# The reciprocals of the softmax row sums move from SBUF to a PSUM bank

## The edit

The tile `rinv` is no longer a buffer in SBUF but the first four columns of the PSUM bank `p_pt`. The reciprocal writes there and the product reads it from there. VectorE first waits on `pt_lo`, which says that its own last read of that bank is over.

```diff
-        rinv = sb("rinv", [P, 4])
...
         p_pt, p_o, p_out, p_y = bank("p_pt"), bank("p_o"), bank("p_out"), bank("p_y")
+        rinv = p_pt[:, 0:4]
...
                     if s < T:
 
+                        dve.wait_ge(pt_lo, unit(g, s))
                         dve.wait_ge(p_exp, unit(g, s + 1))
-                        nc.vector.reciprocal(rinv[:, :], rsum[:, s % 2, :]).then_inc(p_inv, 1)
+                        nc.vector.reciprocal(rinv, rsum[:, s % 2, :]).then_inc(p_inv, 1)
                         dve.wait_ge(p_inv, unit(g, s + 1))
-                        nc.vector.tensor_tensor(pr[:, s % 2, :, :], pr[:, s % 2, :, :], over(rinv[:, :], 4, KW),
+                        nc.vector.tensor_tensor(pr[:, s % 2, :, :], pr[:, s % 2, :, :], over(rinv, 4, KW),
                                                 ALU.mult).then_inc(p_norm, 1)
```

## What the kernel has to compute

```python
s = einsum('bhgnd,bhmd->bhgnm', qg, k) * scale         # 32 query heads, 8 key heads, width 128
s = where((j <= i) & (i - j < 64), s, -inf)
p = softmax(s, axis=-1)                                # the change acts here
o = einsum('bhgnm,bhmd->bhgnd', p, v)
attn = o.reshape(B, N, 32 * 128) @ wo.T
...
_, top_idx = top_k(xn @ W_gate + b_gate, 2)
y_all = relu(einsum('bsd,edh->bseh', xn, W_e) + b_e)   # 8 experts
ffn = take_along_axis(y_all, top_idx[..., None], axis=2).mean(axis=2)
x = x + attn + ffn
```

## Where the time went without the edit

| | before |
|---|---|
| median of 3 runs | 704.79 us (704.79 to 705.60) |
| the profiled execution's own time | 703.54 us |
| its span | 701.8 us |
| TensorE matmuls busy | 678.2 us (97%) |
| TensorE weight loads busy | 577.0 us (82%) |
| VectorE busy | 475.7 us (68%) |
| ScalarE busy | 340.7 us (49%) |
| GpSimd busy | 309.9 us (44%) |
| mean granted TensorE clock | 0.992 of full speed |

### One profiled run, no edit

One profiled execution on the slowest core, in us unless ns is written; L12 is line 12 of the kernel. 1 busy time (PEld: TensorE's weight loads), 2 busy tenths in 40 slices (PEclk: granted clock), 3 DMA queues, 4 the chain that ended last, 5 costly groups with the idle time before them and its releaser, 6 DMA issues.

```text
span 701.8 us, 11244 instructions
## 1 busy us (share of the span) xinstructions
PE 678.2 (97%) x3650; PEld 577.0 (82%) x3650; DVE 475.7 (68%) x778; ACT 340.7 (49%) x888; POOL 309.9 (44%) x280
## 2 busy tenths in 40 slices
PE   6898999999999999999999999999999999999995
PEld 6677888888888888888888878888888888888884
DVE  6777876378854878357773787537884487835884
ACT  3326564366534673256532565436743466425542
POOL 6427560257522382235802566024742248224515
PEclk8999999999999999999999999999999999999999
DMA  7526534246161462534424452424616145353234
GB/s 284 202 82 191 142 85 152 55 86 194 30 181 33 98 189 51 170 67 116 127 86 120 86 152 72 150 55 86 205 21 190 33 98 178 68 152 74 44 82 173
DMA packets 42015, 81.75 MB, mean 116 GB/s; under 512 B 4496, under 2 KB 18832, under 8 KB 42000
## 3 DMA queue, kind: packets, MB, share of 16 engines
q1 hardware_dynamic: 36224, 67.14, 32.6%
q0 software_dynamic: 5776, 14.42, 10.1%
HBM read 61.36 MB, written 12.85 MB: 106 GB/s over the span
## 4 chain that ended last, share of the span: by engine, by line
PE 71%; DVE 12%; ACT 10%; issue 6%; DMA 1%; SPq 0%; ACTq 0%; DVEq 0%
PE p_item L848 30%; PE p_out L1015 13%; PE p_y L848 7%; PE p_out L1019 6%; ACT ring L558 5%; PE p_o L848 4%; DVE ring L817 4%; PE p_pt L987 4%; PE p_scores L974 3%; ACT w_e_hi L471 2%; PE p_scores L976 2%; DVE qT_lo L617 1%; ACT w_o_hi L471 1%; PE p_item L872 1%; DMA acc<-in_x 1%
## 5 line engine op out<-in xcount | busy, mean ns | idle before, releaser
L370 POOL TENSOR_TENSOR w_e_lo<-stage,w_e_hi 128x1024 fp32r<-128x1024 f32 x46 | 117.8, 2767 | 87.7 <-ACT w_e_hi L471 87.6
L558 ACT ACTIVATE ring<-ring,nmax 128x96 f32<-128x96 f32 x256 | 93.1, 368 | 61.3 <-DVE nmax L796 61.2
L376 POOL TENSOR_TENSOR carry<-iota_e 128x1 f32<-128x1 f32 x69 | 23.5, 341 | 208.0 <-ACT y L578 203.7
L817 DVE TENSOR_TENSOR ring<-ring,rinv 128x384 f32<-128x384 f32 x64 | 110.1, 1720 | 2.2
L848 PE MATMUL p_item<-xT_hi,w_q_hi 128*128 128x512 f32 x256 | 105.1, 411 | 0.0
L1015 PE MATMUL p_out<-w_o_hi,oT_hi 128*128 128x512 f32 x256 | 102.3, 400 | 0.8 <-ACT oT_hi L571 0.8
L848 PE MATMUL p_item<-xT_hi,w_q_lo 128*128 128x512 f32 x256 | 100.6, 393 | 0.0
L848 PE MATMUL p_item<-xT_lo,w_q_hi 128*128 128x512 f32 x256 | 100.3, 392 | 0.0
L1015 PE MATMUL p_out<-w_o_lo,oT_hi 128*128 128x512 f32 x256 | 100.0, 391 | 0.0
L571 ACT CAST oT_hi<-p_o 128x512 fp32r<-128x512 f32 x64 | 37.5, 587 | 104.8 <-PE p_o L848 104.1
L617 DVE TENSOR_TENSOR qT_lo<-p_item,qT_hi 128x512 fp32r<-128x512 f32 x64 | 43.2, 685 | 48.1 <-ACT qT_hi L483 48.1
(11 more groups left out here) (164 smaller groups left out, 1538.3 us busy)
## 6 DMA issues: line engine op xcount, KB each, us to landing
stage<-in_we SPq DMA_DIRECT2D x46, 512.0 KB, 5.1
stage<-in_wq SPq DMA_DIRECT2D x16, 512.0 KB, 5.2
stage<-in_wo SPq DMA_DIRECT2D x16, 512.0 KB, 5.1
be_b<-in_be SPq DMA_DIRECT2D x23, 256.0 KB, 3.7
stage<-in_wkv SPq DMA_DIRECT2D x8, 512.0 KB, 4.7
v<-v SPq DMA_DIRECT2D x16, 256.0 KB, 5.3
v<-v SPq DMA_DIRECT2D x32, 96.0 KB, 5.5
y_rows<-y POOLq DMA_DIRECT2D x3, 768.0 KB, 6.3
```

The costliest lines, as they stand in the source:

```text
L370: nc.gpsimd.tensor_tensor(lo_ap, stage[:, SLOT[name], :], F(hi_ap), ALU.subtract).then_inc(w_split, 1)
L558: e = nc.scalar.activation(pr[:, s % 2, c, :], pr[:, s % 2, c, :], ACT.Exp, bias=nmax[:, s % 2, c:c + 1], scale=1.0, accum_out=rsum[:, s % ...
L817: nc.vector.tensor_tensor(pr[:, s % 2, :, :], pr[:, s % 2, :, :], over(rinv[:, :], 4, KW), ALU.mult).then_inc(p_norm, 1)
```

## Forecast, written ahead of the run

It took TensorE to bound the kernel, busy 678.2 of 701.8 us. Waits of 10 to 12 us, less 1 to 2 us given back, made some 9.3 us: 704.8 - 9.3 = 695.5 us, range 690.5 to 701.0.

## On the chip

The kernel now needs 2.2% less time.

| | before | after |
|---|---|---|
| median | 704.79 us | 688.68 us (4 runs, 687.26 to 688.93) |
| ratio | 1 | 0.9779 (95% interval 0.9760 to 0.9798) |
| profiled execution, its own time | 703.54 us | 687.26 us |
| its span | 701.8 us | 685.5 us |
| TensorE matmuls busy | 678.2 us | 670.1 us |

The account below looks back on a forecast made before the run.

Parts of the forecast that it names:

- only its idle time of 23.6 us can come back: On TensorE, busy 678.2 us of a 701.8 us span: at most its idle 23.6 us could be gained.
- nearly all off the path: On VectorE, 64 products at 0.56 us each: 74 us less of its time, nearly all where TensorE does not wait.
- The direct wait for the product: At TensorE's transposes, matmuls waiting for VectorE's product of probabilities and reciprocals: 8.7 us in 9 waits, to be gained.
- load waits: On TensorE's weight-load side, 11.6 us in 17 waits, mostly the same stalls; 1 to 3 us not covered by matmuls.
- waits move to the neighbours: TensorE arrives earlier and may wait for the exponentials or the split of the transposed probabilities: 1 to 2 us lost.
- The new wait and the reciprocal in PSUM: On VectorE, a wait for its own earlier signal and a reciprocal written to PSUM: under 0.05 us a step, nothing visible.

## Review

### Why the prediction was wrong

The main cause of the outcome: VectorE's product of the probabilities and the reciprocals, with both inputs in SBUF, did not finish while GpSimd's subtractions of weights ran, and TensorE waited for it and for the VectorE work queued behind it. With the reciprocals in PSUM it takes 0.55 us instead of a mean of 1.72 us, in each of its 64 executions, and the kernel takes 688.68 us instead of 704.79. The stretch is made by GpSimd: with its subtractions cut to 8 of 1024 columns and the reciprocals left in SBUF, the product took a mean of 0.57 us and a pass 81.47 us, as after the change, against 83.13 us before. The Trainium skill says in "SBUF — State Buffer", section "SBUF: two separate sides", that VectorE and GpSimd share one pair of SBUF ports as an exclusive lock, for which a VectorE operation with two SBUF inputs contends with a GpSimd operation that reads SBUF. The trace agrees, with 553 to 557 ns for 64 products with one PSUM input and up to 4670 ns for those with two SBUF inputs.

What TensorE gained is told below by the distance from each matmul's start to the next one's, compared pair by pair between the two kernels, which issue the same 3650 matmuls. The prediction, step by step:

- *TensorE is the bound, and only its idle time of 23.6 us can come back.* The first half is right, the second is not. Of the 16.3 us of span only 8.1 came out of the idle time; TensorE's busy time fell by the other 8.1 us, from 678.2 to 670.1. Of these, 1.6 us were matmuls at half the granted clock. Most of the rest were delays that the profile does not show as idle: a matmul on 512 columns is recorded as 0.39 us, but the next one can start after 0.23, so a matmul that starts 0.16 us late leaves no gap in the records.
- *The product falls to 0.56 us, giving VectorE 74 us back, nearly all off the path.* Right in mechanism and size: 0.554 us, and the products' total fell by 74.6 us (VectorE's whole busy time by 67.1). How far off the path: with the reciprocals in PSUM in step 5 alone, where the product takes 4.6 us, VectorE had 25.6 us less to do and the kernel took 704.23 us against 703.96.
- *The direct wait for the product is worth 8.7 us and 1 to 3 us of load waits.* Right: TensorE's distances at the transposes shrank by 10.4 us.
- *TensorE arrives earlier, so waits move to the neighbours and 1 to 2 us are given back.* This step failed, and its sign was wrong: 3.8 us came back in place of 1 to 2 us lost. The neighbours had been waiting on the same late VectorE: its queue is in order, so the low part of the transposed probabilities and the low part of the expert rows came late too. What they cost TensorE (2.2 and 1.6 us) vanished with the stretch. These waits were in the view of weight-load waits of the kernel before, 3.2 us in 7 and 1.3 us in 7, under the names of other tiles. Waits did move on, as the prediction feared, where only some products were relieved: with the reciprocals in PSUM in step 0 alone, 1.2 us of the first pass were handed on to the products still stretched.
- *Left out: the clock.* Behind the longest wait of the first pass (1.9 us) the granted clock was 0.50 for 3.4 us (1.2 GHz instead of 2.4), which cost 1.6 us. With the reciprocals in PSUM in step 0 alone, wait and slow stretch were gone. Of the eight kernels that were profiled, four keep this wait and all four have the slow stretch behind it; the four others have neither.
- *The new wait and the reciprocal in PSUM cost nothing visible.* Right: the reciprocal takes 8 ns more, and TensorE's distances show no new gap of 0.1 us in any pass.

So 10.4 us of direct waits, 3.8 us of waits on the neighbours and 1.6 us of clock make 15.8 of the 16.3 us of span. The rest is 1.2 us ahead of the first reciprocal, where the change has no hand in it, and 0.1 us elsewhere, less 0.9 us at the ends. The prediction had 9.3 us.

The runs showed one thing more. A stretched product costs time in a later step too, by way of GpSimd: a late VectorE delays GpSimd's subtractions, and these hold the product of a later step. With the reciprocals in PSUM in step 1 alone the kernel was 7.7 us faster, though TensorE nowhere waited for that step's product itself; with step 3 alone it was 8.6 us faster, with step 0 alone 2.4 us. That makes 18.7 us, but with steps 0, 1 and 3 together it was 14.2 us faster, ratio 0.9789, the same as the full change within the interval. The gains of single steps therefore do not add.

### What to carry to other kernels

When an operation is stretched, add up not only the waits that name it but all waits on the work that stands behind it in the same in-order queue; where the stretch goes, they go with it. Judge a stretch by what TensorE's order has left to do behind it, not by its length: the longest one here (4.6 us, in step 5) was free and two of about 2.5 us (in steps 1 and 3) cost most. A VectorE operation with two SBUF inputs beside long GpSimd operations is worth a look, and one small operand moved into a PSUM bank that is free at that moment can be enough.

### What was not expected of the hardware

- A product that is already begun in the records can be held behind two GpSimd subtractions in a row. In step 5 one begun at 347.33 us, during the first of a pair that ran from 345.98 to 351.32 us, took 4.41 us and ended at 351.74: the second subtraction went ahead of it. The Trainium skill says in "SBUF — State Buffer", section "SBUF: two separate sides", that whichever starts first holds the ports for its whole instruction; the trace shows which one followed when GpSimd had its next operation ready.
- The hold is one-sided here. The mean of the 46 subtractions for the expert weights was 2767 ns before and 2770 ns after.
- Each of the 32 held products of the kernel before ended 0.41 to 0.43 us behind the GpSimd operation that held it, less than the 0.56 us that a free one takes.
- A wait of 1.9 us of TensorE in the first pass was followed by 3.4 us at half the granted clock in each of the four kernels that have it. Waits of about 1 us in later passes were not, and neither was one of 2.1 us that ended at 23.9 us of the span of the kernel after.
